# Gram stage of a two-layer graph network: four buffers of split rows, eight slots for x1, norms picked by GpSimd

### What does this kernel compute?

```python
# x: 50000 x 256 float32; src, dst: 25000 edges; W: 256 x 256; W1: 256 x 1024; W2: 1024 x 256
h = maximum(layernorm(x), 0)
x = x + segment_sum((h @ W.T)[dst] * edge_weight[:, None], src)      # called x1 in the kernel
h = maximum(layernorm(x), 0)
agg = segment_sum(h[src], dst)
g = agg + h
h1 = g @ W1 + b1
h1 = relu((h1 - mean(h1, 0)) * rsqrt(var(h1, 0) + 1e-5) * gamma + beta)
out = x + relu(h1 @ W2 + b2)
```

### What does the change do?

The high and low halves (`gram_in`) get four buffers instead of two. The loads of x1 get eight slots instead of four: the four of before, two in the tile `zeros` and two in the tile `w2_f`, and SyncE issues a chunk's x1 load four chunks earlier; agg keeps four slots. The scales and shifts of each chunk (`norm_now`, two buffers as before) are copied by GpSimd, after its own row and ScalarE's three rows of the chunk that used the buffer; VectorE no longer does this in the Gram stage, but still does in the main stage. The loops of ScalarE, GpSimd and SyncE in this stage are unrolled by eight chunks instead of four.

```diff
--- before.py
+++ after.py
@@ -26,6 +26,7 @@
     LOAD_PARTS = 16 * 3
     DUMP_ROWS = P * QUAD
     AHEAD = 4
+    GRAM_X = 8
 
     RING = (27, 8)
     LEAD = (29, 8)
@@ -41,6 +42,8 @@
     CHUNKS = FULL_CHUNKS + 1
     assert CHUNKS == 2 * GROUPS
 
+    GRAM_SLOTS = 4
+
     ZERO_PIECES = 40
     ZERO_LEN = N * D // ZERO_PIECES // P
     assert ZERO_PIECES * P * ZERO_LEN == N * D and ZERO_LEN >= DUMP_ROWS * D // P and ZERO_PIECES + AHEAD + 1 <= GROUPS
@@ -152,7 +155,7 @@
         hT_lo = [carve(late_r, (2 + s) * HT_SIZE, KB * CHUNK)[0] for s in range(2)]
         hid_hi = [carve(late_r, 4 * HT_SIZE + m * CHUNK, CHUNK)[0] for m in range(4)]
         hid_lo = [carve(late_r, 4 * HT_SIZE + (4 + m) * CHUNK, CHUNK)[0] for m in range(4)]
-        gram_in = [carve(late_r, s * ROWS * 2 * D, ROWS, 2, D)[0] for s in range(2)]
+        gram_in = [carve(late_r, s * ROWS * 2 * D, ROWS, 2, D)[0] for s in range(GRAM_SLOTS)]
 
         late = sb("late", [P, BOTH_LAYERS - (4 * HT_SIZE + 8 * CHUNK)])
         agg_in = [carve(late, s * SLOT, ROWS, D)[0] for s in range(LOADS)]
@@ -169,6 +172,7 @@
         x1_in = [carve(x1_rows, s * SLOT, ROWS, D)[0] for s in range(LOADS)]
         w1_f = sb("w1_f", [P, KB, HID])[:, :, :]
         w2_f = sb("w2_f", [P, MB, D])[:, :, :]
+        gram_x = x1_in + [carve(tile, s * SLOT, ROWS, D)[0] for tile in (zeros[:, :], w2_f.rearrange("p m d -> p (m d)")) for s in range(2)]
         w1_cov = w2_f.rearrange("p m d -> p (m d)").rearrange("p (k n) -> p k n", k=KB)
         w1_hi = sb("w1_hi", [P, KB, HID], F32R)[:, :, :]
         w1_lo = sb("w1_lo", [P, KB, HID], F32R)[:, :, :]
@@ -245,8 +249,10 @@
         stats_taken = sem("stats_taken")
         stats_done = sem("stats_done")
         node_std_ready = sem("node_std_ready")
-        gram_x_loaded = [sem(f"gram_x_loaded{s}") for s in range(LOADS)]
+        gram_x_loaded = [sem(f"gram_x_loaded{s}") for s in range(GRAM_X)]
         gram_a_loaded = [sem(f"gram_a_loaded{s}") for s in range(LOADS)]
+        node_norm_ready = sem("node_norm_ready")
+        gram_picked = sem("gram_picked")
         norm_picked = sem("norm_picked")
         gram_relu = sem("gram_relu")
         gram_last_row = sem("gram_last_row")
@@ -448,8 +454,8 @@
             sp.wait_ge(stats_taken, CHUNKS + 2)
 
             def load_gram_x(t):
-                s = t.slot(LOADS)
-                sp.dma_start(tile_of(x1_in[s], t.n), chunk_of(x1_table, t.n)).then_inc(gram_x_loaded[s], 16)
+                s = t.slot(GRAM_X)
+                sp.dma_start(tile_of(gram_x[s], t.n), chunk_of(x1_table, t.n)).then_inc(gram_x_loaded[s], 16)
 
             def load_gram_agg(t):
                 s = t.slot(LOADS)
@@ -458,12 +464,15 @@
             def load_gram(t):
                 if t.n_above(LOADS - 1):
                     sp.wait_ge(gram_h, t.n + 1)
-                    load_gram_x(t)
+                    if (t + LOADS).below(CHUNKS):
+                        load_gram_x(t + LOADS)
                 load_gram_agg(t)
-            for c in range(LOADS):
+            sp.wait_ge(agg_zeroed, 16 * ZERO_PIECES)
+            sp.wait_ge(w12_split, 1)
+            for c in range(GRAM_X):
                 load_gram_x(Turn(0, 0, c))
             sp.wait_ge(layers[1].retired, GROUPS + AHEAD)
-            turns(sp, CHUNKS, LOADS, 4, load_gram)
+            turns(sp, CHUNKS, LOADS, 6, load_gram, per=GRAM_X)
             sp.wait_ge(gram_h, CHUNKS + LOADS)
 
 
@@ -584,16 +593,29 @@
                     pool.wait_ge(l.scattered[t % 2], (t // 2 + 1) * (16 * QUAD))
                     pool.sem_inc(l.retired, 1)
 
+            def gram_pick(t):
+                s = t.slot(2)
+                pool.tensor_copy(norm_now[s][:, 0, :], node_rstd[:, bass.ds(t.n, 1), :].rearrange("p c j -> p (c j)"))
+                pool.tensor_copy(norm_now[s][:, 1, :], node_shift[:, bass.ds(t.n, 1), :].rearrange("p c j -> p (c j)")).then_inc(gram_picked, 1)
+
             def gram_norm(t):
                 s, (p, j) = t.slot(2), shape_of(t.n)
                 r = j - 1
-                pool.wait_ge(norm_picked, t.n + 1)
-                pool.wait_ge(gram_x_loaded[t.slot(LOADS)], t.use(LOADS) * 16 + 16)
+                pool.wait_ge(gram_picked, t.n + 1)
+                pool.wait_ge(gram_x_loaded[t.slot(GRAM_X)], t.use(GRAM_X) * 16 + 16)
                 pool.wait_ge(gram_h, t.n + LOADS - 1)
                 pool.sem_inc(pool_gate, 1)
-                pool.tensor_scalar(relu_ln[s][0:p, r, :], x1_in[t.slot(LOADS)][0:p, r, :], norm_now[s][0:p, 0, r:r + 1],
+                pool.tensor_scalar(relu_ln[s][0:p, r, :], gram_x[t.slot(GRAM_X)][0:p, r, :], norm_now[s][0:p, 0, r:r + 1],
                                    norm_now[s][0:p, 1, r:r + 1], ALU.mult, ALU.add).then_inc(gram_last_row, 1)
-            turns(pool, CHUNKS, 0, 4, gram_norm)
+                if (t + 2).below(CHUNKS):
+                    pool.wait_ge(gram_relu, t.n + 1)
+                    pool.wait_ge(gram_last_row, t.n + 1)
+                    pool.sem_inc(pool_gate, 1)
+                    gram_pick(t + 2)
+            pool.wait_ge(node_norm_ready, 1)
+            gram_pick(Turn(0, 0, 0))
+            gram_pick(Turn(0, 0, 1))
+            turns(pool, CHUNKS, 0, 4, gram_norm, per=GRAM_X)
 
 
         @block.scalar
@@ -695,14 +717,14 @@
             def relu_norm(c, s, load):
                 p, j = shape_of(c)
                 for r in range(j - 1):
-                    ins = act.activation(relu_ln[s][0:p, r, :], x1_in[load][0:p, r, :], ACT.Relu,
+                    ins = act.activation(relu_ln[s][0:p, r, :], gram_x[load][0:p, r, :], ACT.Relu,
                                          scale=norm_now[s][0:p, 0, r:r + 1], bias=norm_now[s][0:p, 1, r:r + 1])
                 return ins
 
             def gram_norm(t):
-                s = t.slot(LOADS)
-                act.wait_ge(norm_picked, t.n + 1)
-                act.wait_ge(gram_x_loaded[s], t.use(LOADS) * 16 + 16)
+                s = t.slot(GRAM_X)
+                act.wait_ge(gram_picked, t.n + 1)
+                act.wait_ge(gram_x_loaded[s], t.use(GRAM_X) * 16 + 16)
                 act.wait_ge(gram_h, t.n + LOADS - 1)
                 relu_norm(t.n, t.slot(2), s).then_inc(gram_relu, 1)
 
@@ -713,14 +735,14 @@
                 act.wait_ge(gram_h, t.n + LOADS + 1)
                 act.wait_ge(gram_used, t.n + 1)
                 p, j = shape_of(t.n)
-                act.activation(gram_in[s][0:p, 0:j, 0, :], h[s][0:p, 0:j, :], ACT.Copy).then_inc(gram_hi, 1)
+                act.activation(gram_in[t.slot(GRAM_SLOTS)][0:p, 0:j, 0, :], h[s][0:p, 0:j, :], ACT.Copy).then_inc(gram_hi, 1)
             gram_norm(Turn(0, 0, 0))
-            turns(act, CHUNKS, 0, 4, gram)
+            turns(act, CHUNKS, 0, 4, gram, per=GRAM_X)
 
             def prepare(n, s, k, half):
                 p, j = shape_of(n)
                 if half == 0:
-                    act.wait_ge(norm_picked, CHUNKS + n + 1)
+                    act.wait_ge(norm_picked, n + 1)
                     act.wait_ge(main_loaded[s], 32 * k + 32)
                 for r in halves(j)[half]:
                     ins = act.activation(relu_ln[s % 2][0:p, r, :], x1_in[s][0:p, r, :], ACT.Relu,
@@ -731,7 +753,7 @@
 
             prepare(0, 0, 0, 0)
             prepare(0, 0, 0, 1)
-            act.wait_ge(gram_used, CHUNKS + 2)
+            act.wait_ge(gram_used, CHUNKS + GRAM_SLOTS)
             act.activation(gram0[:, :], ps_a[:, 0, :], ACT.Copy)
             act.activation(gram1[:, :], ps_a[:, 1, 0:D + P], ACT.Copy).then_inc(bn_act, 1)
 
@@ -1017,8 +1039,7 @@
                 dve.tensor_copy(norm_now[s][:, 0, :], node_rstd[:, bass.ds(c, 1), :].rearrange("p c j -> p (c j)"))
                 dve.tensor_copy(norm_now[s][:, 1, :], node_shift[:, bass.ds(c, 1), :].rearrange("p c j -> p (c j)")).then_inc(norm_picked, 1)
 
-            pick_norm(0, 0)
-            pick_norm(1, 1)
+            dve.sem_inc(node_norm_ready, 1)
 
             def gram_add(t):
                 s, p, j = t.slot(2), *shape_of(t.n)
@@ -1028,15 +1049,13 @@
                 dve.wait_ge(gram_lo, t.n + 1)
                 dve.scalar_tensor_tensor(h[s][0:p, 0:j, :], relu_ln[s][0:p, 0:j, :], 0.0, agg_in[t.slot(LOADS)][0:p, 0:j, :],
                                          ALU.max, ALU.add).then_inc(gram_h, 1)
-                if (t + 2).below(CHUNKS):
-                    pick_norm(t.n + 2, s)
 
             def gram(t):
                 s, p, j = t.slot(2), *shape_of(t.n)
                 if (t + 1).below(CHUNKS):
                     gram_add(t + 1)
                 dve.wait_ge(gram_hi, t.n + 1)
-                dve.tensor_tensor(gram_in[s][0:p, 0:j, 1, :], h[s][0:p, 0:j, :], gram_in[s][0:p, 0:j, 0, :].bitcast(F32),
+                dve.tensor_tensor(gram_in[t.slot(GRAM_SLOTS)][0:p, 0:j, 1, :], h[s][0:p, 0:j, :], gram_in[t.slot(GRAM_SLOTS)][0:p, 0:j, 0, :].bitcast(F32),
                                   ALU.subtract).then_inc(gram_lo, 1)
             gram_add(Turn(0, 0, 0))
```

(6 more changed lines are left out.)

### What does the profiler show before the change?

The page is one execution under the profiler, slowest core; times in us unless marked ns, Lnnn a source line. Parts: engine busy times, 40 slices in busy tenths (PEclk is TensorE's granted clock), DMA queues, the critical chain, the costliest instruction groups (busy, mean ns, idle before and its releaser), DMA issues.

```text
span 3854.9 us, 57297 instructions
## 1 busy us (share of the span) xinstructions
PE 3418.6 (89%) x17108; PEld 2899.8 (75%) x17108; DVE 2279.5 (59%) x5133; ACT 2125.0 (55%) x3435; POOL 1155.8 (30%) x899
## 2 busy tenths in 40 slices
PE   0378887587877879999999999999999999999999
PEld 0367777576766657778888888888888888888888
DVE  0356665576565579955555555555555555555555
ACT  0255555323222279956666666666666666666665
POOL 6667777688888744400000000000000000000000
PEclk9888988788888889999999999999999999999999
DMA  9988877577777799933433433433333343343342
GB/s 343 338 201 192 191 191 141 140 169 163 157 161 154 169 319 378 363 120 113 125 116 111 125 118 109 124 121 109 121 124 109 116 129 109 115 130 109 114 125 69
DMA packets 305855, 619.83 MB, mean 161 GB/s; under 512 B 34997, under 2 KB 186800, under 8 KB 299856
## 3 DMA queue, kind: packets, MB, share of 16 engines
q1 hardware_dynamic: 229440, 515.46, 40.4%
q0 software_dynamic: 75264, 102.81, 15.6%
q10 hardware_dynamic: 1072, 0.76, 0.1%
HBM read 412.83 MB, written 257.28 MB: 174 GB/s over the span
## 4 chain that ended last, share of the span: by engine, by line
PE 63%; POOL 19%; DMA 8%; issue 7%; DVE 1%; ACT 1%; POOLq 0%; DVEq 0%; SPq 0%; ACTq 0%
PE ps_a L1303 28%; PE ps_b L1317 19%; PE ps_b L1318 10%; POOL x_table L554 7%; POOL agg_table L554 7%; POOL edge_tiles L544 4%; DMA x_table<-in_x 4%; PE ps_a L1261 3%; PE ps_a L1263 2%; DMA x_table<-edge_tiles,scatter_now 2%; PE ps_a L1262 2%; DMA agg_table<-edge_tiles,scatter_now 1%; POOL edge_ring L544 1%; DVE late_r L1039 0%; DMA edge_tiles<-x_table,gather_ids 0%
## 5 line engine op out<-in xcount | busy, mean ns | idle before, releaser
L1317 PE MATMUL ps_b<-w_hl,late_r 128*128 128x512 f32 x3128 | 1129.2, 397 | 0.0
L1145 DVE TENSOR_TENSOR late_r<-hid,late_r 128x512 fp32r<-128x512 f32 (+1 forms) x784 | 537.4, 685 | 813.6 <-ACT late_r L767 813.6
L762 ACT ACTIVATE hid<-ps_a,bn_bias,bn_scale 128x512 f32<-128x512 f32 (+1 forms) x784 | 608.8, 777 | 733.9 <-PE ps_a L1303 733.9
L1303 PE MATMUL ps_a<-late_r,w_hi 128*128 128x512 f32 x3136 | 983.5, 395 | 0.0
L1318 PE MATMUL ps_b<-w_hl,late_r 128*128 128x256 f32 x3128 | 877.6, 281 | 0.0
L1317 PEld LDWEIGHTS ps_b<-w_hl,late_r 128*128 128x128 f32 x3128 | 588.1, 188 | 137.9 <-issue 0.5
L1303 PEld LDWEIGHTS ps_a<-late_r,w_hi 128*128 128x128 f32 x3136 | 540.4, 188 | 107.9
L1303 PE MATMUL ps_a<-late_r,w_lo 128*128 128x512 f32 x1568 | 612.3, 390 | 0.0
L1318 PEld LDWEIGHTS ps_b<-w_hl,late_r 128*128 128x128 f32 x3128 | 591.2, 189 | 26.3
L767 ACT ACTIVATE late_r<-hid 128x512 fp32r<-128x512 f32 (+1 forms) x784 | 494.8, 631 | 71.7
L1231 PE MATMUL ps_b<-edge_tiles,edge_same 128*128 128x256 f32 x1568 | 408.2, 426 | 0.0
(11 more groups left out here) (126 smaller groups left out, 4408.2 us busy)
## 6 DMA issues: line engine op xcount, KB each, us to landing
x_rows<-x_table SPq DMA_DIRECT2D x291, 512.0 KB, 4.4
late<-agg_table SPq DMA_DIRECT2D x194, 512.0 KB, 5.8
x_table<-in_x SPq DMA_DIRECT2D x10, 5000.0 KB, 32.3
agg_table<-zeros SPq DMA_DIRECT2D x40, 1250.0 KB, 5.4
hT_table<-h_turned SPq DMA_DIRECT2D x388, 128.0 KB, 2.5
hT_f<-hT_table SPq DMA_DIRECT2D x97, 512.0 KB, 3.7
out<-zeros SPq DMA_DIRECT2D x97, 512.0 KB, 6.7
x_table<-edge_tiles,scatter_now POOLq DMA_INDIRECT x196, 4.1
```

The source lines that it names most:

```text
L762: act.activation(hid[m % 2][:, 0:w].rearrange("p (r a b) -> p r a b", a=BANDS, b=SQUARE), by_row, ACT.Relu, scale=bn_scale[:, m:m + 1], bi ...
L1145: dve.tensor_tensor(hid_lo[m % 4][:, 0:w], hid[m % 2][:, 0:w], hid_hi[m % 4][:, 0:w].bitcast(F32), ALU.subtract).then_inc(hid_lo_ready, 1)
L1303: ins = pe.matmul(ps_a[:, 2 + m % 2, 0:w], w_part[:, kb, cols], h_part[:, kb * w:(kb + 1) * w], start=(t == 0), stop=(t == len(terms) - 1))
L1317: pe.matmul(ps_b[:, r, :], hid_hi[m % 4][:, cols], w2, start=(m == 0), stop=(m == MB - 1), skip_group_check=True)
```

### How long did it take before?

| | |
|---|---|
| Measured, median of 3 | 3866.1 us |
| The profiled execution's own time | 3856.75 us |
| Its span | 3854.9 us |
| TensorE matmul, busy share of the span | 89% |
| VectorE | 59% |
| ScalarE | 55% |
| GpSimd | 30% |
| Granted TensorE clock, mean | 0.95 |

### What was expected?

The prediction took a ring through two split-row buffers to bound the Gram stage at 2.765 us a chunk; opened, 2.57 us, so 0.195 us times 98 chunks saves 19 us: 3866 less 19 is 3847 us, range 3840 to 3860.

### What happened to the run time?

The edit cost 0.63% of the run time.

The changed kernel takes 3890.62 us (median of 4 runs, 3886.96 to 3893.82), the kernel before 3867.11 us in the same measurement (median of 4); the ratio is 1.0063, 95% interval 1.0051 to 1.0075. That is 23.5 us slower, where 19 us faster was forecast. Its profiled execution took 3886.96 us, its span is 3884.9 us.

What follows compares the result with a forecast made beforehand.

Steps and rivals of the forecast that it cites:

- room for two small copies: Gram stage, GpSimd: 22.17 us of work in 50, 1.23 us a chunk, so the two picks fit.
- a ring through the two buffers of split rows: Gram stage: ScalarE, VectorE and TensorE pass two buffers in 5.5 us for two chunks, the measured pace; four buffers open it.
- ScalarE, TensorE and the transfers limit a chunk to 2.57 us: Gram stage, ring open: ScalarE 2.53 us, TensorE 2.52, transfers 2.47 a chunk; expected 2.57, 0.195 us less.
- the transfers can follow at over 400 GB/s: Gram stage loads: 424 GB/s with a backlog, 2.47 us a chunk; at about 390 GB/s, 2.69 us and only 7 us gain.
- The rival that came true: Gram stage: picks on GpSimd take 0.9 us each, over 3.0 us a chunk, about 3890 us; slower had 0.05.
- The four more x1 loads ahead of the stage: Before the Gram stage: eight x1 slots put four loads ahead of it; no size given.
- taking the picks off VectorE: Gram stage, VectorE: 2.61 us a chunk less 0.14 us for the picks, so 2.47 us.

### Why was the prediction wrong?

The forecast was 19 us faster, and the change made the kernel 23.5 us slower.

**The main cause.** In this kernel GpSimd's instructions, which read SBUF, stand still while VectorE works on an instruction that reads two inputs from SBUF, and the change gave GpSimd two more instructions in every chunk, the copies of the scales and shifts (the picks). Each chunk has two such VectorE instructions of 1.2 us back to back. A 128x4 copy that takes GpSimd 0.18 us alone took a median of 1.19 us, GpSimd's row of 0.55 us came up to 1.54 us, and GpSimd with its two new copies needed 3.03 us a chunk against a pace of 2.765 us before. With only these copies moved to GpSimd the kernel took 3889.7 us; with buffers and slots changed and the picks left on VectorE 3867.9 us. With the second inputs of VectorE's two instructions read from PSUM, agg and the high half so left out of the arithmetic, and every wait, load and copy of the changed kernel in place, the copies took 0.18 to 0.19 us and the kernel 3844.7 us. The Trainium skill, "SBUF — State Buffer", section "Who interferes with whom", says that a VectorE instruction with two SBUF inputs contends with a GpSimd instruction that reads SBUF. The traces agree: the same copy has a median of 1.19 us beside two SBUF inputs and of 0.19 us beside one.

**The step that failed first: that GpSimd had 1.23 us of work a chunk and room for two small copies.** GpSimd's 22.17 us busy in 50 were read as work. Only 0.55 us of each 1.23 was work, as the row shows when it runs free; the rest was waiting behind VectorE, and each new instruction added its own wait. The cue stood in the profile before: between 1400 and 1600 us every row lasted 1.18 to 1.28 us, while the tile view has durations from 0.55 to 1.60 us for what is, in all rows but one, the same shape:

```profile
L594 POOL TENSOR_SCALAR late<-x_rows,norm_now x98: 550/1272/1596, 1367.5 to 1637.0; 128x256 f32<-128x256 f32 x97, 112x256 f32<-112x256 f32 x1
```

Here the longer durations of one shape were a wait and not a cost.

**The second step that failed: that a ring through the two buffers of split rows set the pace of 2.765 us.** The forecast's ring (ScalarE writes the high half, VectorE the low half, TensorE reads both and frees the buffer) added up to the measured pace, but in the kernel before the high half was ready at 1501.99 + 1.06 = 1503.05 us and the low half started at 1503.37, only once VectorE was free. These lines of the kernel before stand around that moment:

```profile
1501.94 1.37 DVE L1029 SCALAR_TENSOR_TENSOR late<-late 128x1024 f32<-128x1024 f32 x1
...
1503.74 1.28 POOL L594 TENSOR_SCALAR late<-x_rows,norm_now 128x256 f32<-128x256 f32 x1 [1.50 <-DVE norm_now L1018]
...
1504.75 1.34 DVE L1029 SCALAR_TENSOR_TENSOR late<-late 128x1024 f32<-128x1024 f32 x1 [0.16 <-DVE late_r L1039]
```

VectorE's instructions stand there one behind the other: 1.29 us addition (1501.94 to the picks at 1503.23), 0.14 us picks, 1.21 us subtraction, and 0.14 to 0.17 us until the next addition, 2.78 to 2.81 us together. That last gap is not GpSimd's doing, as it is 0.13 us too in the kernel before with VectorE's second inputs from PSUM, where the row ended 0.33 us before the addition. What GpSimd's row costs VectorE lies in the addition: it starts before the row has ended and takes 1.29 us to the picks, against 1.14 us with the second inputs from PSUM. With four buffers and eight slots and the picks on VectorE the kernel took 3867.9 us, ratio 1.0008 (0.9998 to 1.0017). So VectorE, with its addition drawn out beside GpSimd's row, set the pace, and the ring did not. The ring was probably the next limit: with VectorE's second inputs from PSUM, two buffers and the picks on VectorE gave 2.70 us a chunk (3859.5 us), and four buffers, eight slots and the picks on GpSimd 2.56 us (3844.7 us). Which of the three parts of the change brought this is open.

**The step that held, under a condition.** It was forecast that once the ring is open, ScalarE, TensorE and the transfers limit a chunk to 2.57 us, and that the transfers can follow at over 400 GB/s. They did, at 2.56 us by the starts of VectorE's additions and 409 GB/s, but only in the kernel in which VectorE's second inputs came from PSUM, so that GpSimd was not held up.

**The rival that came true.** The forecast named picks of 0.9 us each on GpSimd, over 3.0 us a chunk and 3890 us, and gave all of "slower" a chance of 0.05. The size was right (two copies at 0.9 us are 1.8 us; their medians were 0.66 and 1.19 us), but partly by luck: the forecast gave no reason for the price and did not name VectorE's two instructions. It set against it the 0.07 us that a copy costs VectorE, which says nothing of what the same copy waits for on GpSimd.

**Smaller terms.** The four more x1 loads ahead of the stage stood in the forecast without a price. In the five traces with eight slots the wait before the last four scatters of the edge stage is 7.2 to 8.2 us, in the three with four slots 3.1 to 3.2 us: some 4.5 us lost there. Whether the whole time shows it is not resolved: the picks moved alone, with four slots, took 3889.7 us and the whole change 3890.6 us. And taking the picks off VectorE was counted as 0.14 us less work a chunk. But with no picks on any engine after the second chunk, and the buffers and slots of the change, the kernel took 3877.1 us. The likely reason is that the picks on VectorE also held GpSimd's row back until the addition was over; without them it started earlier and stood behind both VectorE instructions, for 2.36 us or more. If this run is taken as the step between, 0.10 us of the 0.26 us a chunk that the change cost lie in this timing (2.765 to 2.87) and 0.16 us in the copies themselves (2.87 to 3.03).

### What carries over to other kernels?

Before work goes to GpSimd, look at what VectorE does at the same moment: if it runs long instructions with two SBUF inputs, price every GpSimd instruction that reads SBUF, however small, at the length of the VectorE instruction it may meet (here 1.2 us), or of both where two follow each other (here up to 2.6 us for 0.55 us of work), and do not read GpSimd's busy share as work. Compare the shortest and the median duration of one shape: a wide gap (0.55 and 1.27 us here) was contention in this kernel, and calls for a look at what ran beside the long ones. When several engines are all above 90% busy, name the limit by finding the one whose instructions start back to back, and test a ring of waits for slack: an input that was ready 0.3 us before it was used showed here that the ring was not tight.

### What was not expected of the hardware?

- GpSimd's row is not let in between two VectorE instructions that follow each other without a gap: in the kernel without picks after the second chunk it mostly took 2.36 to 2.55 us and ended after both. With VectorE's instructions cut into rows it likewise ended only after the last of the four pieces of the subtraction. A 128x4 copy does get in there (in the changed kernel it ended 0.05 us after the first of the two). Why the row does not is open; no run separated it.
- The hold works the other way too: VectorE's addition took 1.31 to 1.40 us instead of 1.23 us when it started before GpSimd's row had ended, in the kernel before and in the one with the picks back on VectorE.
- The plain loads of SyncE's queue reached 409 to 410 GB/s over 150 us in the changed kernel with VectorE's second inputs from PSUM (eight slots for x1, four for agg), where the 377 GB/s of the kernel before, at a busy share of 1.00, had looked full. A share of 1.00 did not mean that the transfers were the limit.
- With eight instead of four loads queued just before the last scatters, GpSimd waited 7.2 to 8.2 us instead of 3.1 to 3.2 us for the scatters before them.
